# 16-head causal attention with scores in both layouts, the mask added by TensorE and the row minima taken alone by VectorE

**Trace summary.** The page is one execution under the profiler, slowest core; times in us unless marked ns, Lnnn a source line. Parts: engine busy times, 40 slices in busy tenths (PEclk is TensorE's granted clock), DMA queues, the critical chain, the costliest instruction groups (busy, mean ns, idle before and its releaser), DMA issues.

```text
span 1303.2 us, 19974 instructions
## 1 busy us (share of the span) xinstructions
PE 1078.3 (83%) x7172; PEld 874.6 (67%) x7172; DVE 796.3 (61%) x2133; ACT 527.2 (40%) x1242; POOL 298.6 (23%) x197
## 2 busy tenths in 40 slices
PE   6787888877778989898888989899988785299993
PEld 5675777766667866565565656677767665289993
DVE  3556655445676567667665676566474557289881
ACT  2223222233222257666666677011214332166661
POOL 6003222133344000000000101200000023658874
PEclk9889888989899986999999989788998886599997
DMA  8330000001000000000000000000000012267764
GB/s 225 109 142 1 1 1 1 1 30 36 1 9 1 1 1 1 2 2 1 33 2 2 3 32 7 28 1 1 1 1 17 17 50 101 81 165 200 185 135 95
DMA packets 41002, 55.95 MB, mean 43 GB/s; under 512 B 5690, under 2 KB 31164, under 8 KB 40624
## 3 DMA queue, kind: packets, MB, share of 16 engines
q1 hardware_dynamic: 32720, 45.13, 10.6%
q0 software_dynamic: 8192, 9.65, 4.7%
HBM read 39.47 MB, written 19.35 MB: 45 GB/s over the span
## 4 chain that ended last, share of the span: by engine, by line
PE 49%; DVE 11%; ACT 6%; issue 5%; POOL 1%; DMA 1%; DVEq 0%; POOLq 0%; SPq 0%; ACTq 0%
PE ring L772 26%; PE s_bank L772 9%; PE o_bank L772 5%; PE pt_bank L862 5%; PE pt_bank L772 2%; ACT prob L1263 1%; PE pt_bank L1166 1%; DVE hid_hl L1744 1%; DVE prob L1616 1%; DVE stats L1482 1%; PE ring L799 1%; DVE xT_hl L1563 1%; DVE probT L1626 1%; POOL summed L753 1%; DVE hid_hl L1753 1%
## 5 line engine op out<-in xcount | busy, mean ns | idle before, releaser
L772 PE MATMUL ring<-wide_hl,hid_hl 128*128 128x256 f32 x1344 | 184.9, 298 | 30.1 <-DVE hid_hl L1744 23.7
L772 PEld LDWEIGHTS ring<-wide_hl,hid_hl 128*128 128x128 f32 x1344 | 176.3, 204 | 37.6 <-DVE hid_hl L1744 27.4
L1263 ACT ACTIVATE prob<-prob,negmax 128x256 f32<-128x256 f32 (+3 forms) x288 | 158.9, 554 | 55.3 <-DVE negmax L1616 55.0
L862 PE MATMUL pt_bank<-ident,prob 128*128 128x128 f32 x720 | 124.9, 298 | 29.5 <-DVE probT L1626 11.7
L862 PEld LDWEIGHTS pt_bank<-ident,prob 128*128 128x128 f32 x720 | 83.0, 148 | 70.0 <-issue 33.9
L1616 DVE CUSTOM_DVE_ANT_0 prob<-s_bank,causal 128x128 f32<-128x128 f32 (+3 forms) x224 | 103.4, 483 | 38.2 <-PE s_bank L772 28.5
L772 PE MATMUL ring<-xT_hl,proj_hl 128*128 128x512 f32 x336 | 100.9, 450 | 14.0 <-DVE xT_hl L1563 13.0
L694 POOL TENSOR_TENSOR xn<-xn,rows 128x1024 f32<-128x1024 f32 x12 | 45.9, 3828 | 288.1 <-DVE xn L1500 288.1
L1228 ACT ACTIVATE xT_hl<-ring 128x512 fp32r<-128x512 f32 x64 | 36.6, 595 | 153.3 <-PE ring L799 153.2
L772 PE MATMUL ring<-xT_hl,wide_hl 128*128 128x512 f32 x384 | 95.2, 408 | 3.2 <-DVE xT_hl L1563 3.2
L772 PEld LDWEIGHTS ring<-xT_hl,proj_hl 128*128 128x128 f32 x336 | 68.8, 215 | 37.3 <-DVE xT_hl L1563 14.9
(11 more groups left out here) (231 smaller groups left out, 2144.4 us busy)
## 6 DMA issues: line engine op xcount, KB each, us to landing
qk<-in_w_rows SPq DMA_DIRECT2D x32, 512.0 KB, 4.4
slots_x<-kvm SPq DMA_DIRECT2D x20, 256.0 KB, 4.5
probT<-slots_x SPq DMA_DIRECT2D x16, 260.0 KB, 3.5
fold_raw<-in_fold_w SPq DMA_DIRECT2D x2, 1024.0 KB, 7.3
vodd<-in_L_tok_wup SPq DMA_DIRECT2D x4, 512.0 KB, 7.4
vodd<-in_L_tok_wdown SPq DMA_DIRECT2D x4, 512.0 KB, 3.8
rows<-in_top_t SPq DMA_DIRECT2D x4, 512.0 KB, 3.6
summed<-h SPq DMA_DIRECT2D x4, 512.0 KB, 2.9
```

What stands on the lines that cost most here:

```text
L772: return pe.matmul(out, lhsT, rhs, start=start, stop=stop, **kw)
L862: ins = pe.transpose(pt_bank[n % 2][:, kt * P:(kt + 1) * P], item_slot(u, i)[:, kt * P:(kt + 1) * P], ident[:, :])
L1263: act.activation(item_slot(u, i)[:, 0:w], item_slot(u, i)[:, 0:w], ACT.Exp, scale=-1.0, bias=negmax[:, n % 16:n % 16 + 1], accum_out=total ...
```

**Timings so far.**

| what | value |
|---|---|
| time, median of 3 (lowest to highest) | 1303.18 us (1302.46 to 1309.08) |
| the profiled execution's own time, its span | 1305.0 us, 1303.2 us |
| busy: TensorE, VectorE, ScalarE, GpSimd | 1078.3, 796.3, 527.2, 298.6 us |
| matmuls | 7172 |
| TensorE transposes into pt_bank | 124.9 us busy, x720 |
| mask and minimum on VectorE, the group from s_bank | 103.4 us busy, x224 |
| exponentials on ScalarE | 158.9 us busy, x288 |

**Computes.**

```python
B, T, C = (4, 512, 256); NUM_HEADS = 16; HEAD_DIM = 16
def proj(W):
    return einsum('btc,oc->bto', x, W).reshape(b, t, h, hd).transpose(0, 2, 1, 3) * c ** -0.5
k = proj(W_key); q = proj(W_query); v = proj(W_value)
scores = einsum('bhqd,bhkd->bhqk', q, k) * hd ** (-0.5)
scores = where(causal, scores, -inf)
weight = softmax(scores, axis=-1)
out = einsum('bhqk,bhkd->bhqd', weight, v)
out = out.transpose(0, 2, 1, 3).reshape(b, t, h * hd)
out = einsum('bto,po->btp', out, W_proj) * W_proj.shape[-1] ** (-0.5)
```

**Change tried.** In the 16-head stage the scores are made in both layouts. In the first (queries on the partitions), TensorE adds the mask as a further product into the same PSUM bank (a diagonal of 1e30 times a strict triangle), and VectorE only takes the row minima, a reduction without an output tile. The minima, split in a high and a low part, are transposed to rows. In the second layout (keys on the partitions), TensorE makes the scores again, adds the row minimum by a third product with ones, and ScalarE takes the exponential from a whole bank of 512 (or 256) columns; GpSimd zeroes the masked triangle of the diagonal blocks. The weights come out turned, so that their transposes, the copies, the widening and the second copy of the values fall away. The padding of the values is ones, so that the row sum comes out of the product with the values; each group of four heads (a quad) is then transposed, divided, and at the end of the batch transposed once more. The work goes in "fills" of one PSUM bank, 12 per quad; the first layout runs 18 fills ahead of the second, and every step of the loop interleaves one fill of each.

```diff
...
+QUADS = HEADS // 4
+FILLS = 12
+LEAD = 18
+HEADS_FILLS = B * QUADS * FILLS
...
+KEY_AT = {(0, 2): "T0", (0, 4): "T1", (0, 9): "q0", (1, 9): "k0", (1, 11): "q1", (2, 1): "k1", (2, 3): "q2", (2, 9): "k2",
+          (2, 11): "v0", (3, 1): "q3", (3, 3): "k3", (3, 9): "v1"}
+LAST_AT = {(0, 11): "y0", (1, 1): "y1", (1, 3): "z0", (1, 5): "z1"}
...
+def score_pieces(i):
+    if i < 4:
+        return [(i, 3, 0)]
+    if i < 8:
+        return [(i - 4, 2, 0), (i - 4, 0, 3 * P)]
+    return [(i - 8, 1, 0)]
+def weight_pieces(i):
+    if i < 4:
+        return [(i, 0, 0)]
+    if i < 8:
+        return [(i - 4, 1, 0), (i - 4, 3, 3 * P)]
+    return [(i - 8, 2, 0)]
+WEIGHED = {0: 0, 1: 1, 3: 2, 2: 3}
...
+                        for kt, after, first_fill, c0 in ((0, 4, 0, 0), (1, 8, 4, 0), (3, 8, 4, 3 * P), (2, 12, 8, 0)):
+                            if kt == 2:
+                                cells = weights[:, 8:10, :].rearrange("p a (x n) -> p (a x) n", x=2)[:, :, 0:P]
+                            else:
+                                cells = weights[:, first_fill:first_fill + 4, c0:c0 + P]
+                            pool.wait_ge(we_exped, FILLS * t + after)
+                            pool.affine_select(out=cells, in_=cells, compare_op=ALU.is_ge, fill=0.0, base=0,
+                                               pattern=[[0, 4], [1, P]], channel_multiplier=-1).then_inc(we_cut, 1)
...
-                    pe.wait_ge(masked, n0 + max(i // 2 * 2 - 2, 0))
-                    if i == 3 and not same_last(u):
-                        pe.wait_ge(ring_drained[1], BANK1_USES)
-                    r0, c = 32 * (2 * (j % 2) + e), 2 * g + j // 2
-                    for y, keys in enumerate((mh_hi[p], mh_lo[p])):
-                        ins = mm(s_bank[i % 4][:, 0:w], mh_q[p][r0:r0 + 32, c, qt * P:w], keys[r0:r0 + 32, c, 0:w],
-                                 y == 0, y == 1, tile_position=(r0, 0))
...
+            def fill(g, i):
+                if i is not None:
+                    su, sc = quad_of(i // FILLS)
+                    sp = su % 2
+                    if i % FILLS == 0:
+                        drained(pe, (su, f"q{sc}"))
+                        drained(pe, (su, f"k{sc}"))
+                    if i >= 2:
+                        pe.wait_ge(sc_least, i - 1)
+                if g is not None:
+                    wu, wc = quad_of(g // FILLS)
+                    wp = wu % 2
+                    if g % FILLS == 0:
+                        drained(pe, (wu, f"m{wc}"))
+                    if g >= 2:
+                        pe.wait_ge(we_exped, g - 1)
+                ours = weight_pieces(g % FILLS) if g is not None else []
+                ahead = score_pieces(i % FILLS) if i is not None else []
+                for x in range(max(len(ours), len(ahead))):
+                    for y in range(2):
+                        if x < len(ours):
+                            j, kt, c0 = ours[x]
+                            r = slice(32 * j, 32 * j + 32)
+                            keys = (mh_hi, mh_lo)[y][wp]
+                            out = we_bank[g % 2][:, c0:c0 + T - kt * P]
+                            mm(out, keys[r, wc, kt * P:(kt + 1) * P], mh_q[wp][r, wc, kt * P:T], y == 0, False,
+                               tile_position=(32 * j, 0))
+                        if x < len(ahead):
+                            sj, qt, s0 = ahead[x]
+                            sr = slice(32 * sj, 32 * sj + 32)
+                            keys = (mh_hi, mh_lo)[y][sp]
+                            if y == 1:
+                                mm(sc_bank[i % 2][:, s0 + qt * P:s0 + (qt + 1) * P], far_b[:, :], before[:, :], False, False)
+                            ins = mm(sc_bank[i % 2][:, s0:s0 + (qt + 1) * P], mh_q[sp][sr, sc, qt * P:(qt + 1) * P],
+                                     keys[sr, sc, 0:(qt + 1) * P], y == 0, y == 1, tile_position=(32 * sj, 0))
+                            if y == 1 and x == len(ahead) - 1:
+                                ins.then_inc(sc_full, 1)
+                    if x < len(ours):
+                        ins = mm(out, ones_w[r, :], least_rows[(g // FILLS) % 2][r, kt * P:T], False, True, tile_position=(32 * j, 0))
+                        if x == len(ours) - 1:
+                            ins.then_inc(we_full, 1)
+            def weigh_heads(t, kt):
+                u, c = quad_of(t)
+                pe.wait_ge(we_cut, 4 * t + WEIGHED[kt] + 1)
+                if kt == 0:
+                    if c == 0:
+                        drained(pe, (u, "v0"))
+                        drained(pe, (u, "v1"))
+                    if t >= 2:
+                        pe.wait_ge(av_taken, t - 1)
+                bank = av_bank[t % 2]
+                for j in range(4):
+                    hd, c0 = 4 * c + j, {0: j, 1: 4 + j, 3: 4 + j, 2: 8 + j // 2}[kt]
+                    n0 = {0: 0, 1: 0, 3: 3 * P, 2: 2 * P * (j % 2)}[kt]
+                    ins = mm(bank[32 * j:32 * j + 32, kt * P:T], vals[u % 2][:, kt, 32 * hd:32 * hd + 32],
+                             weights[:, c0, n0:n0 + T - kt * P], kt == 0, kt == 2, tile_position=(0, 32 * j))
+                ins.then_inc(av_full, 1)
...
+            def least_turned(key):
+                bank = ring_free(pe, key)
+                u, c = key[0], int(key[1][1])
+                t = (u - HEADS_FIRST) * QUADS + c
+                pe.wait_ge(least_split, 2 * t + 2)
+                for qt in range(TT):
+                    ins = pe.transpose(bank[:, qt * P:(qt + 1) * P], least_cols[t % 2][:, qt, :], ident[:, :])
+                ins.then_inc(ring_full, 1)
+            def sums_turned(key):
+                bank = ring_free(pe, key)
+                u, c = key[0], int(key[1][1])
+                pe.wait_ge(av_taken, (u - HEADS_FIRST) * QUADS + c + 1)
+                for qt in range(TT):
+                    ins = pe.transpose(bank[:, qt * P:(qt + 1) * P], sums[:, qt * P:(qt + 1) * P], ident[:, :])
+                ins.then_inc(ring_full, 1)
...
-                    for i in opening(u):
-                        scores(u, i)
-                    for k in range(PAIRS):
-                        for x, i in ahead_of(u, k):
-                            if x > u and i == 0:
-                                for key in prep_keys(x)[2:-2]:
-                                    drained(pe, key)
-                            scores(x, i)
-                        turn(u, 2 * k)
-                        turn(u, 2 * k + 1)
-                        if k >= 3 and k % 2 == 1:
-                            weigh(u, (k - 3) // 2, o_uses)
...
+                        pe.wait_ge(odd_cleared, 5)
+                        for i in range(LEAD):
+                            fill(None, i)
+                            if i == LEAD - 4:
+                                heads_key((u, "m0"))
+                    for c in range(QUADS):
+                        t = (u - HEADS_FIRST) * QUADS + c
+                        for f in range(FILLS):
+                            i = FILLS * t + f + LEAD
+                            fill(FILLS * t + f, i if i < HEADS_FILLS else None)
+                            for key in fill_keys(u, c, f):
+                                heads_key(key)
+                            if t and f == 1:
+                                weigh_heads(t - 1, 1)
+                            if t and f == 2:
+                                weigh_heads(t - 1, 3)
+                            if t and f == 3:
+                                weigh_heads(t - 1, 2)
+                            if f == 7:
+                                weigh_heads(t, 0)
...
+            def weights_exp(g):
+                t, f = g // FILLS, g % FILLS
+                act.wait_ge(we_full, g + 1)
+                if t and f in (0, 4, 8):
+                    act.wait_ge(av_full, 4 * (t - 1) + {0: 1, 4: 3, 8: 4}[f])
+                if f < 8:
+                    cells, bank = weights[:, f, :], we_bank[g % 2][:, :]
+                else:
+                    c0 = f % 2 * 2 * P
+                    cells, bank = weights[:, 8 + (f - 8) // 2, c0:c0 + 2 * P], we_bank[g % 2][:, 0:2 * P]
+                act.activation(cells, bank, ACT.Exp, scale=-1.0).then_inc(we_exped, 1)
+            def sums_take(t):
+                act.wait_ge(av_full, 4 * t + 4)
+                if not t:
+                    act.wait_ge(zeroed, 16 * (ZEROINGS + 2))
+                if t:
+                    u, c = quad_of(t - 1)
+                    filled(act, (u, f"n{c}"))
+                act.activation(sums[:, :], av_bank[t % 2][:, :], ACT.Copy).then_inc(av_taken, 1)
...
+            def scores_least(i):
+                t = i // FILLS
+                dve.wait_ge(sc_full, i + 1)
+                for j, qt, c0 in score_pieces(i % FILLS):
+                    ins = dve.tensor_reduce(least[:, t % 2, j, qt:qt + 1], sc_bank[i % 2][:, c0:c0 + (qt + 1) * P], AX.X, ALU.min)
+                ins.then_inc(sc_least, 1)
```

(160 more changed lines are left out.)

210 lines of the change are left out of this document (78 added, 132 removed).

**Outcome.** The kernel now needs 17.0% more time.

| | before | after |
|---|---|---|
| time, median of 4 | 1303.58 us | 1525.58 us (1518.58 to 1533.95) |
| ratio, 95% interval | | 1.1696 (1.1617 to 1.1774) |
| 16-head stage, first score product to the router products of the next stage | 475.77 to 817.01: 341.2 us | 475.37 to 1047.76: 572.4 us |
| granted clock of TensorE in it | 0.92 | 0.60 |
| busy TensorE in it | 299.8 us | 566.5 us |

The stage grew by 231 us and the span by 226 us (1303.2 to 1529.0), so the other stages changed little (5 us less in all).

A forecast was written before the change was run, and what follows sets the result against it. TensorE was taken to bound the 16-head stage: +34 +5 -26 = +13 us per batch, less waits cut from about 11 to 6 us, so +7 to +8 per batch, close to +28 us in all: 1330 us, range 1272 to 1375.

The forecast's parts named there:

- TensorE stay the bound: 16-head stage: TensorE leads, 69.09 and 70.43 us busy per 80 us window, against 51.5 to 54.4 for VectorE and ScalarE.
- 13 us of work per batch: TensorE, 16-head stage: +34 for score products, +5 for more transposes, -26 for removed weight transposes, net +13 us per batch.
- fewer waits: 16-head stage: fewer handoffs cut TensorE's waits for VectorE and ScalarE from about 11 to 6 us per batch.
- Two 512-column products side by side: Score products on TensorE: a pair in two row groups takes 0.34 us, or 0.33 ns per column.
- The strongest way to the other side: Fills overlap in four row groups, weight loads hide: fills 35 us, batch 76, kernel 1270 us; faster in general had 0.34.
- this barrier: Fills: the mask product takes all rows and splits pairs; one product in five runs alone, about 7 us more per batch.
- the masks: Mask products on TensorE in the 16-head stage: 64 per batch cost an estimated 5 us.

**Why the prediction was wrong.**

- **The work came out near the sum, in part by luck.** The prediction let TensorE stay the bound and gain 13 us of work per batch, of which 5 to 6 come back as fewer waits: +28 us, 1330 us in all (its own terms give 8 us per batch, 32 us and a few more). TensorE did stay the bound: it sits idle for 5.9 us of the whole changed stage, and VectorE and ScalarE are down to 192 and 158 us busy. Time multiplied by the granted clock, the stage grew from 314 to 343 us, +29. That count is too low, since a fill that took 1.24 us at the full clock took 2.09 us, and not twice 1.24, at half of it; with that ratio the estimate is +66 us. And the waits fell from 41.4 to 5.9 us, some 9 us per batch instead of 5 to 6, so the products themselves added 16 us per batch or more (an estimate: 29 and 35.5 us over four batches), not 13. These misses are small beside the 222 us.
- **The step that failed: every term was priced at the clock of the rows before.** Two 512-column products side by side were taken at 0.34 us, as rows at a clock of 0.96 to 0.98 show them. After the change the step from a 512-column product to the next in its row group is 0.34 us at the full clock too (609.60 to 609.94), but at 0.50, where the clock stood for most of the stage, it is 0.59 us (640.43 to 641.02). Nothing in the sum asked whether the new mix of products would keep the clock; a change of it was put at nothing without a reason. The trace of before could have raised the question: from 480 to 510 us of the same stage the clock was 0.50 there, and TensorE was busy for the whole of 495 to 505 us.
- **The main cause of the 222 us is the granted clock.** It fell from 0.92 to 0.60 in the stage, which grew from 341.2 to 572.4 us. At 0.92 the changed stage would take 373 us by time multiplied by the clock and 412 us with the ratio of the fill, so that 160 to 199 of the 231 us are the fall of the clock (estimates). Runs that changed the products moved the clock and the time with it: with the same products and columns over 128 rows instead of 32 (and another output) the clock was 0.98 and the kernel took 1343.8 us, 182 us less than the change; with 768 more products of 128 rows that add zeros, the clock was 0.83 and the kernel took 1450.1 us, 75 us less. More work made it faster, so neither the amount of work nor a limit that grows with what the array computes explains the time.
- **Being busy did not help.** The changed kernel's TensorE was busy for 80.00 us of 80 at clocks of 0.55 to 0.68. The Trainium skill, "TensorE: Matmul & The Clock Gate", Part 1, gives two states, 1.2 GHz when idle and 2.4 GHz when busy, and says that activity releases the throttle. The traces show the two levels, and that added work releases it, but not that a busy TensorE gets 2.4 GHz: here the measurement decides, and what counts is not the busy time that the profile shows.
- **The strongest way to the other side did not come.** It needed the ones, the low products and the next fill's high products to overlap in all four row groups (1270 us). The mask product over 128 rows stands between them: nothing runs beside it, and the low product before it runs alone. The prediction had priced this barrier at about 7 us per batch and the masks at 5, some 48 us in all. With the mask product left out at 32 rows the kernel took 1353.8 us, 172 us less: the stage's work at full speed fell by some 60 to 82 us (estimates), and its clock rose from 0.60 to 0.72. At 128 rows, where nothing overlaps anyway, leaving it out saved only 22.6 us. The Trainium skill, "TensorEngine Tiling (Array Packing)", Key Properties, says that a change of tiling mode drains the engine; the rows agree: at the full clock the next product starts 0.16 us after the mask where it has 32 rows (610.25 to 610.41), and 0.04 us after it where all products have 128 rows (642.76 to 642.80 in that run).
- **What stays open.** That products of 32 rows bring the low clock and work over 128 rows lifts it is shown in its direction, but no rule for it was found. In the kernel before, the 160 transposes per batch that the change removes are products over 128 rows, in between the 32-row scores. Their loss fits the fall, and they were not put back alone. They do not keep the clock up by themselves either: with them in place it stood at 0.50 from 480 to 510 us and at 0.96 to 0.98 later. With the 768 added products, too, it was 0.53 up to 560 us and 0.93 from 640 to 720 us, with the same products all the while. So what ran before counts beside the mix: in the changed kernel each rise came with a projection of 128 rows, and the mix after it seldom held it for long. With both layouts in one row group, 32 rows at a time, the clock was 0.57 and the kernel took 1634.9 us: the step from 32 rows to two times 32 hardly moves the clock.

**What to carry to other kernels.**

Before a change replaces products over all 128 rows by row-tiled ones, ask what it does to TensorE's clock, not only to its work: read the granted clock of each stage beside the busy time, and in finer windows than the stage, and compare durations only at the same clock. Row-tiled products lose what they gain by running side by side if the clock falls with them: here the same products contracted over 128 rows, one after another, took 182 us less (that variant sums four heads, so it shows the price and is no replacement). Before a full-row product goes into every fill as a barrier, ask whether it can be left out. A mask that only serves a minimum may be left out where the weights are zeroed later anyway: here that was worth 172 us. The minimum over more columns is still a safe bias as long as the exponentials do not underflow.

**What the runs showed of the hardware that was not expected.**

- TensorE without a single gap was granted 1.2 GHz for long stretches: 0.50 in the stretch from 595.23 to 598.97 us, busy 3.74 of 3.74 us. After a projection of six products over 128 rows it stood at 1.00 for the next 6.72 us, and after mostly 32-row products there it was back at 0.52.
- The same kinds of products ran at either level: in the kernel before at 0.50 from 495 to 505 us, TensorE always busy, and at 1.00 from 520 to 525 us. At half the clock a fill took 1.69 times as long, not twice.
- Work that computes nothing can pay: 768 products that add zeros raised the stage's clock from 0.60 to 0.83 and cut 75 us.
- A product over 128 rows between row-tiled ones costs more than itself: one fill took 1.24 us with a mask product of 0.16 us in it and 0.90 us without, both at the full clock; the product behind the mask started 0.16 us after it, and 0.04 us where it had 128 rows too.
